# State-space layer with routed experts: expert rows gathered by on-chip token numbers, scan with its output product two chunks behind

**Trace summary.** One profiled execution on the slowest core, in us unless ns is written; L12 is line 12 of the kernel. 1 busy time (PEld: TensorE's weight loads), 2 busy tenths in 40 slices (PEclk: granted clock), 3 DMA queues, 4 the chain that ended last, 5 costly groups with the idle time before them and its releaser, 6 DMA issues.

```text
span 756.2 us, 10367 instructions; the slowest of 8 cores (742.7 to 756.2 us)
## 1 busy us (share of the span) xinstructions
PE 609.0 (81%) x3062; PEld 280.8 (37%) x3062; DVE 396.5 (52%) x407; ACT 350.5 (46%) x416; POOL 184.7 (24%) x244
## 2 busy tenths in 40 slices
PE   1669899739468868998799989994887887887885
PEld 1434344314123323443344434442443443433432
DVE  3578866514035444452333332356787687777761
ACT  3749875604144444654133200005556656656752
POOL 3796012365651301000000000004223223224210
PEclk9998999959779989999999999996999999999998
DMA  8937989896599999422899985749799898999801
GB/s 226 281 84 120 164 146 162 169 266 237 200 181 188 200 169 184 120 85 92 190 267 311 255 167 143 164 112 239 200 154 208 196 187 172 191 167 195 196 29 55
DMA packets 126196, 133.69 MB, mean 177 GB/s; under 512 B 82688, under 2 KB 91136, under 8 KB 125632
## 3 DMA queue, kind: packets, MB, share of 16 engines
q1 hardware_dynamic: 107936, 88.64, 48.9%
q0 software_dynamic: 18208, 44.39, 32.9%
HBM read 94.02 MB, written 45.61 MB: 185 GB/s over the span
## 4 chain that ended last, share of the span: by engine, by line
PE 30%; issue 21%; POOL 15%; ACT 11%; DMA 11%; DVE 4%; SPq 3%; DVEq 2%; ACTq 0%; POOLq 0%
PE PA L835 16%; POOL xsd L601 5%; ACT SQJ L1079 4%; PE PZ L748 4%; POOL WE L582 4%; ACT GGN L1095 4%; DMA XR<-x 4%; PE PA L731 3%; DMA WT<-wx 3%; POOL RMS L678 2%; DVE GG L1333 2%; ACT YB L1067 2%; DMA XTT<-xsd 2%; SPq L442 2%; DVEq L1332 2%
## 5 line engine op out<-in xcount | busy, mean ns | idle before, releaser
L1128 DVE SCALAR_TENSOR_TENSOR ACC<-XB,CF,ACC 128x1024 f32<-128x1024 bf16 x108 | 138.8, 1286 | 141.5 <-ACT ACC L979 132.3
L731 PE MATMUL PA<-XN,WT 128*128 128x512 bf16 x576 | 139.4, 396 | 16.0 <-DMA WT<-wx 13.3
L748 PE MATMUL PZ<-WZ,XN 128*128 128x512 bf16 x512 | 121.7, 391 | 37.1 <-DMA WZ<-wz 17.0
L835 PE MATMUL PA<-WE,XTT 128*128 x624 | 138.9, 385 | 6.5 <-issue 4.1
L920 PE MATMUL PZ<-WOUT,GTT 128*128 128x512 bf16 x512 | 115.9, 385 | 0.4 <-ACT GTT L1074 0.4
L1288 DVE CAST YST<-PA 128x1024 bf16<-128x1024 f32 x39 | 47.8, 1225 | 96.0 <-PE PA L835 92.4
L835 PEld LDWEIGHTS PA<-WE,XTT 128*128 128x128 bf16 x624 | 61.7, 99 | 83.4 <-issue 13.5
L731 PEld LDWEIGHTS PA<-XN,WT 128*128 128x128 bf16 x576 | 57.1, 101 | 90.3 <-issue 31.4
L748 PEld LDWEIGHTS PZ<-WZ,XN 128*128 128x128 bf16 x512 | 50.5, 100 | 104.2 <-issue 49.5
L996 ACT ACTIVATE ZST<-PZ 128x512 bf16<-128x512 f32 x64 | 36.8, 598 | 86.2 <-DMA szd<-ZST 40.1
L1067 ACT CAST YB<-PA 128x1024 bf16<-128x1024 f32 x32 | 32.1, 1003 | 92.3 <-PE PA L891 92.3
(11 more groups left out here) (129 smaller groups left out, 632.8 us busy)
## 6 DMA issues: line engine op xcount, KB each, us to landing
WE<-we POOLq DMA_DIRECT2D x64, 256.0 KB, 20.0
ysd<-YST SPq DMA_DIRECT2D x39, 256.0 KB, 3.6
XR<-x SPq DMA_DIRECT2D x16, 512.0 KB, 17.4
sxd<-SXF SPq DMA_DIRECT2D x32, 256.0 KB
szd<-ZST SPq DMA_DIRECT2D x64, 128.0 KB
WOS<-wo SPq DMA_DIRECT2D x16, 512.0 KB, 5.4
SZ<-szd SPq DMA_DIRECT2D x16, 512.0 KB
XC<-x SPq DMA_DIRECT2D x16, 512.0 KB, 4.7
```

The costliest lines, as they stand in the source:

```text
L731: li = e.matmul(PA[:, (n % 2) * 1024 + j * 512: (n % 2) * 1024 + (j + 1) * 512], WT[b][:, k * 128:(k + 1) * 128], XN[:, k * L + half * D + ...
L748: li = e.matmul(PZ[:, (u % 2) * 512:(u % 2 + 1) * 512], XN[:, k * L + c * 128:k * L + (c + 1) * 128], WZ[blk % 2][:, k * 512:(k + 1) * 512 ...
L835: li = e.matmul(PA[:, (s % 2) * 1024 + j * 512: (s % 2) * 1024 + (j + 1) * 512], XTT[s % 3][:, k * 128:(k + 1) * 128], WE[k][:, bass.ds(fi ...
L1128: li = e.scalar_tensor_tensor(ACC[b][:], XB[b][:, 4 - t:1028 - t], CF[:, C_CW + ft * 4 + t:C_CW + ft * 4 + t + 1], ACC[b][:], ALU.mult, AL ...
```

**Starting point.**

| what | value |
|---|---|
| time, median of 3 runs | 757.74 us (754.67 to 758.12) |
| profiled execution, its own time | 757.76 us |
| its span, slowest core | 756.2 us |
| first stage (projections, routing), TensorE done at | about 358 us |
| second stage (39 expert slots) | about 364 to 509 us |
| third stage (scan) to the end | about 509 to 756 us |
| busy TensorE, VectorE, ScalarE, GpSimd | 609.0, 396.5, 350.5, 184.7 us |
| TensorE waits in the first stage: WZ load, WT loads, ZST | 17.0, 13.3, 15.6 us |
| TensorE busy of 73 us, 436 to 509 | 69.32 us |

**Task.**

```python
xn = _layernorm(x)
# branch 1: a Mamba-2 layer (2048 inner channels, 32 heads, state 128)
z, xBC, dt = jnp.split(xn @ in_proj_w, ...)
xBC = silu(causal_conv4(xBC)); dt = softplus(dt + dt_bias)
state = state * exp(A * dt_t) + (x_t * dt_t) * B_t;  y_t = state . C_t     # scan over tokens
g = (y + x_part * D) * silu(z)
g = g * rsqrt(mean(g ** 2) + EPS) * norm_w
ssm = g @ out_proj_w
# branch 2: the two best of 8 experts for every token
w, sel = top_k(xn @ gate_w.T, 2);  w = softmax(w)
moe = sum over the two: w * (xn @ expert_w[sel].T)
return x + ssm + moe
```

**Modification.** The sorted copy in HBM is gone. The normalised tokens are stored once in token order (16 plain stores), VectorE builds one-hot rows and 32 small matmuls turn them into the token number of each slot row, and GpSimd gathers each slot's rows by these numbers. TensorE transposes the slot (8 transposes of 128x128) and ScalarE copies it to SBUF. The order of the weight loads in GpSimd's queue changes. In the scan the output product of chunk c-2, and on VectorE `expert_sum(c-1)` and `finish(c-2)`, now stand in iteration c. The z units have four store buffers instead of three. The diff, cut to its core:

```diff
-    xsd = nc.dram_tensor("xsd", [NSLOT * 128, D], BF16, kind="Internal").ap()
+    xnd = nc.dram_tensor("xnd", [L, D], BF16, kind="Internal").ap()
...
         z_mm = sem("z_mm")
         z_ev = sem("z_ev")
-        z_st = [sem("z_st%d" % i) for i in range(3)]
+        z_st = [sem("z_st%d" % i) for i in range(4)]
...
+            def store_tokens(c):
+                if c < 8:
+                    e.wait_ge(xn_act, c + 1)
+                elif c % 2:
+                    e.wait_ge(xn_act, 8 + (c - 7) // 2)
+                else:
+                    e.wait_ge(xn_pool, (c - 6) // 2)
+                e.dma_start(out=xnd[c * 128:(c + 1) * 128, :], in_=XNT[c][:]
+                            ).then_inc(xnd_st, 16)
...
+            for c in range(NCH):
+                store_tokens(c)
...
-            def slot_in(s):
-                b = s % 3
-                if s == 0:
-                    e.wait_ge(xs_sc, 16 * (NPAD + 32))
-                    e.wait_ge(xh_mm, NXU)
-                if s >= 3:
-                    e.wait_ge(e_mm, s - 2)
-                e.dma_start_transpose(out=v3(XTT[b][:], NK),
-                                      in_=xsd[s * 128:(s + 1) * 128, :]
-                                      ).then_inc(xs_ld[b], 16)
...
-            chunk_x(1)
             chunk_z(1)
+            chunk_x(2)
+            chunk_z(2)
...
-            def scatter(rows, at_):
+            def slot_in(s):
+                if s == 0:
+                    e.wait_ge(ids_ev, 2)
+                    e.wait_ge(xnd_st, 16 * NCH)
+                    e.wait_ge(xh_mm, NXU)
+                if s >= 3:
+                    e.wait_ge(st_tr, s - 2)
                 e.indirect_dma_start(
-                    out=xsd, out_offset=bass.IndirectOffsetOnAxis(
-                        ap=at_, axis=0),
-                    in_=XNT[rows][:], in_offset=None).then_inc(xs_sc, 16)
+                    out=XST[s % 3][:], out_offset=None, in_=xnd,
+                    in_offset=bass.IndirectOffsetOnAxis(
+                        ap=IDX[:, s:s + 1], axis=0)
+                ).then_inc(xs_ld[s % 3], 16)
...
-            for i in range(4):
-                expert(i)
+            expert(0)
+            expert(1)
             z_weights(1)
-            e.wait_ge(route, 1)
-            for c in range(NCH):
-                scatter(c, PU1[:, c:c + 1])
-                scatter(c, PU2[:, c:c + 1])
-            for j in range(NPAD):
-                scatter(j, PADU[:, j:j + 1])
+            expert(2)
+            expert(3)
+            e.wait_ge(xn_tr, NCH)
+            e.wait_ge(xnd_st, 16 * NCH)
+            expert(6)
+            expert(7)
             proj_weights(11)
             z_weights(2)
             expert(4)
             proj_weights(12)
             e.wait_ge(dec, 1)
-            e.wait_ge(route, 2)
+            e.wait_ge(ids_ev, 2)
             expert(5)
-            e.wait_ge(xs_sc, 16 * (NPAD + 32))
-            proj_weights(13)
-            expert(6)
-            proj_weights(14)
-            expert(7)
-            proj_weights(15)
+            for ft in range(13, 16):
+                proj_weights(ft)
             z_weights(3)
             proj_weights(16)
             proj_weights(17)
...
+            for s in range(NSLOT):
+                slot_in(s)
...
+            def slot_ids():
+                tp_wait(e, ("ids", 0))
+                dst = tpb(("ids", 0))[:, 0:80]
+                for g in range(4):
+                    e.wait_ge(hot, g + 1)
+                    for i in range(8):
+                        li = e.matmul(dst, HOTP[g % 2][:, i * 128:
+                                                       (i + 1) * 128],
+                                      HOTV[g % 2][:, i * 80:(i + 1) * 80],
+                                      start=(g == 0 and i == 0),
+                                      stop=(g == 3 and i == 7))
+                    li.then_inc(ids_mm, 1)
...
+            def slot_transpose(s):
+                e.wait_ge(xs_ld[s % 3], 16 * (s // 3 + 1))
+                tp_wait(e, ("slot", s))
+                dst = tpb(("slot", s), True)
+                for k in range(NK):
+                    li = e.transpose(dst[:, k * 128:(k + 1) * 128],
+                                     XST[s % 3][:, k * 128:(k + 1) * 128],
+                                     ident)
+                li.then_inc(st_tr, 1)
...
+            slot_transpose(0)
             for s in range(NSLOT):
+                if s + 1 < NSLOT:
+                    slot_transpose(s + 1)
                 slot_expert(s)
...
-            for c in range(NCH + 1):
-                if c < NCH - 1:
-                    p_half(c, 0)
-                if c < NCH:
-                    y_half(c, 0)
-                if c >= 1:
+            for c in range(NCH + 2):
+                for h in range(2):
+                    if c < NCH - 1:
+                        p_half(c, h)
+                    if c < NCH:
+                        y_half(c, h)
+                if 1 <= c <= NCH:
                     y_transpose(c - 1)
-                if c < NCH - 1:
-                    p_half(c, 1)
-                if c < NCH:
-                    y_half(c, 1)
-                if c >= 1:
-                    out_proj(c - 1)
+                if c >= 2:
+                    out_proj(c - 2)
...
+                if u >= 4:
+                    e.wait_ge(z_st[u % 4], 16 * (u // 4))
...
+            def slot_t_out(s):
+                e.wait_ge(st_tr, s + 1)
+                if s >= 2:
+                    e.wait_ge(e_mm, s - 1)
+                e.copy(XTT[s % 2][:], tpb(("slot", s), True)
+                       ).then_inc(st_ev, 1)
+
+            slot_t_out(0)
+            for s in range(NSLOT):
+                if s + 1 < NSLOT:
+                    slot_t_out(s + 1)
+                if 2 <= s < 18:
+                    out_weight(s - 2)
...
                     y_out(c, 0)
+                    y_out(c, 1)
                 if c >= 1:
                     yt_out(c - 1, 0)
                     yt_out(c - 1, 1)
                 if c < NCH:
-                    y_out(c, 1)
                     weigh(c)
...
+            def one_hot(g):
+
+                i8 = slice(g * 8, (g + 1) * 8)
+                e.drain()
+                e.tensor_tensor(v3(CMP[:], 8), inner(POSF[:, i8], 8, 40),
+                                mid(CF[:, C_J128S:C_J128S + 40], 8, 40),
+                                ALU.is_ge)
+                e.drain()
+                e.reduce_sum(SLOT[:, i8], v3(CMP[:], 8), axis=AX.X)
+                e.drain()
+                e.scalar_tensor_tensor(OFFS[:, i8], SLOT[:, i8], -128.0,
+                                       POSF[:, i8], ALU.mult, ALU.add)
+                e.tensor_tensor(v3(HIT[:], 8), inner(SLOT[:, i8], 8, 40),
+                                mid(CF[:, C_IOTS:C_IOTS + 40], 8, 40),
+                                ALU.is_equal)
+                if g >= 2:
+                    e.wait_ge(ids_mm, g - 1)
+                e.drain()
+                e.tensor_tensor(v3(HOTP[g % 2][:], 8),
+                                inner(OFFS[:, i8], 8, 128),
+                                mid(CB[:, B_IOT:B_IOT + 128], 8, 128),
+                                ALU.is_equal)
+                hv = v3(HOTV[g % 2][:], 8)
+                e.tensor_scalar(hv[:, :, 0:40], v3(HIT[:], 8),
+                                CF[:, C_IOTP:C_IOTP + 1], None, ALU.mult)
+                c0 = C_CHK + (g % 2) * 8
+                e.tensor_tensor(hv[:, :, 40:80], v3(HIT[:], 8),
+                                inner(CF[:, c0:c0 + 8], 8, 40), ALU.mult
+                                ).then_inc(hot, 1)
+
+            def ids_out():
+                e.wait_ge(ids_mm, 4)
+                ps = tpb(("ids", 0))
+                e.tensor_copy(IDF[:], ps[:, 0:40])
+                e.drain()
+                e.scalar_tensor_tensor(IDF[:], ps[:, 40:80], 128.0, IDF[:],
+                                       ALU.mult, ALU.add).then_inc(ids_ev, 1)
+                e.drain()
+                e.tensor_copy(IDX[:], IDF[:]).then_inc(ids_ev, 1)
...
+                if 13 <= n < 17:
+                    one_hot(n - 13)
+                if n == 17:
+                    ids_out()
...
-            for c in range(NCH + 1):
+            for c in range(NCH + 2):
                 if c < NCH - 1:
                     state_new(c, 0)
                 if c < NCH:
...
                 if c + 1 < NCH:
                     decay_x(c + 1)
                     skip_x(c + 1)
-                if c < NCH:
-                    expert_sum(c)
-                if c >= 1:
-                    finish(c - 1)
+                if 1 <= c <= NCH:
+                    expert_sum(c - 1)
+                if c >= 2:
+                    finish(c - 2)
```

More of the change, by code:

```diff
@@ L25 @@
 NSLOT = 39
-NPAD = 7
 EPS = 1e-5
@@ L42 @@
 C_IOTS = 354
[L43 to L47, removed]
+C_J128S = 394
+C_IOTP = 434
+C_CHK = 435
+C_MSEG = 451
+C_MAFT = 579
+C_MMID = 707
+C_END = 835
 B_ID = 0
@@ L52 @@
```

(125 more changed lines are left out.)

**Estimate beforehand.** The prediction took the scan to be bound by a loop of latencies, not a busy engine, and the second stage by TensorE. Its terms: 758 + 58 + 8 + 17 + 4 - 18 = 827 us, between 796 and 850.

**Effect.** Slower: a run takes 7.0% more time than it did.

The changed kernel takes 811.07 us (median of 4 runs) against 757.93 us in the same comparison: 1.0703 times as long, 95% interval 1.0646 to 1.076, so slower by 7.0%. The profiled execution took 810.35 us with a span of 808.8 us. In some executions the cores of one die run at a lower granted clock and take some per cent longer: the ratios leave these executions out, so the ratio is the number to read where a median holds one, and a profile that holds such cores is read on a core of the other die.

A forecast was written before the change was run, and what follows sets the result against it.

The forecast's parts named there:

- The weighting's wait: In the scan, squaring starts about 4.6 us later behind the weighting; net 3.9 us for each of 15 chunks, 58 us.
- transposes that leave the loop: In the scan, with the transposes out of the loop, about 1.1 us a chunk come back.
- a slower TensorE clock: In the scan, TensorE's longer idle time costs perhaps 0.4 us a chunk of slow clock.
- One output product more at the end: At the scan's end, one output product more stands behind the last transposes, about 8 us.
- The transposes in the second stage: On nearly always busy TensorE, eight transposes a slot add about 0.45 us, 17 us for 39 slots.
- The first product of the second stage: At the second stage's start, the first slot now waits for the last z store, 4 us.
- The first stage: The wait for WZ goes, but full DMA engines limit the gain: 18 us of some 46 off, possibly 0 to 45.

**Why the prediction was right, and what it missed.**

The main cause: the new order of the scan cost about 70 us (with the old scan in the otherwise changed kernel the time was 744.72 us, against 811.07 us), while the rest of the change gained about 16 us. Putting the output product two chunks behind is not what cost it. Two waits are, which the reordering made beside it. ScalarE's squaring (SQJ) stands behind a weighting, and the weighting waits for an expert sum that VectorE now does behind the gating of the chunk to be squared. And SyncE issues the loads of SX, the scan's input, behind the store of a finished chunk, which now comes a chunk later. With U1 double buffered and the loads issued one chunk earlier, both waits are gone and the kernel takes 731.95 us: 3.8% faster than before, and faster than with the old order of the scan.

The forecast was 827 us, between 796 and 850, and slower with a chance of 0.93. The direction, the place and one of the two mechanisms were right. Term by term:

- The weighting's wait. The forecast let the squaring start 4.6 us later, took back 1.1 us for transposes that leave the loop and added 0.4 us for a slower TensorE clock: 3.9 us a chunk, 58 us in all. The scan did lose 60.9 us from first to last squaring, but that the two agree is partly luck: a wait that was priced too high and one that was not foreseen nearly cancel. With the SX loads issued a chunk earlier, so that the weighting's wait acts alone, a chunk took 16.88 us on average against 14.30: 2.6 us a chunk, 39 us. The other 22 us came with the late loads. The 4.6 us were right (from the end of the gating to the squaring 4.66 us, 0.1 before). So were the transposes (from ScalarE's first copy of y to its second 2.31 us, 3.30 before) and the clock (0.85 us in about every second chunk, where two pairs of matmuls took 1.01 and 1.06 us instead of 0.59 each). The forecast left out what came back elsewhere: GpSimd's first step of the root fell from 1.30 to 0.23 us, because it no longer runs beside VectorE's expert sum, 1.1 us a chunk.
- The late SX loads were not in the forecast at all: this is the step that it missed. It followed the new order on TensorE, ScalarE and VectorE, and not on SyncE, whose list waits for them. SyncE loads chunk c+3 after it has stored chunk c-1, and that store waits for `finish(c-1)`, which moved from iteration c to c+1. The lead of the loads shrank by one chunk. The loads themselves did not become slower: on the slowest core they took 7.0 to 15.1 us from issue to landing before and 7.0 to 13.2 us after. In the changed kernel 6 chunks waited 20.3 us for SX; with the weighting's wait removed, 12 chunks waited 55.5 us and the time was still 4.0% above before.
- The two gains don't add. Removing the weighting's wait alone gained 23 us, removing the loads' wait alone 26 us (each uncertain by about 7 us), removing both 82 us. On one core of each kernel a chunk took 13.06 us without either wait, 16.88 with the weighting's alone, 16.62 with the loads' alone and 18.36 with both. That is 3.8, 3.6 and 5.3 us more, so here both together cost more than either and less than the sum. A late load also delays the expert sum behind it and so the weighting; a longer chunk in turn gives the loads more time, so that fewer are late. What the loads' wait costs alone differs by core: on four of the eight cores it was only 1.8 to 2.2 us a chunk, and there the two waits nearly add (5.3 to 6.0 us with both). The kernel's time is that of the slowest core. Had only one of the two been removed, it would have looked like a third of the cause.
- One output product more at the end, forecast at 8 us: 7.4 us (from the last squaring to the end 29.1 us, 21.7 before).
- The transposes in the second stage, forecast at 0.45 us a slot and 17 us in all, cost 9.8 us. A slot took 3.90 us, which is the 3.45 us of its products and the 0.45 us that was forecast (half of the 1.05 us read for 16 transposes would have been 0.53). But the slots before took 3.70 us (144.3 us for 39), not 3.45: TensorE had lost about 0.25 us a slot in waits (2.4 us in all for transposed rows, 4.1 us in which it waited for nothing that the profile shows) and at a clock of 0.98, and most of that is gone. The forecast added the new work and took nothing off.
- The first product of the second stage, forecast 4 us later because the first slot would now wait for the last z store: 2.1 us, and for another reason. TensorE's wait here for GT, which VectorE makes once the z stores have landed, was there before (3.4 us) and did not grow (3.3 us). New are the transposes of the first two slots (1.87 us), ahead of the first product, and ScalarE's copy of them.
- The first stage, forecast at 18 us gained out of a possible 45: 27.2 us. TensorE's 17.0 us wait for the z weights (WZ) went, and ScalarE's waits for z stores fell from 40.1 to 1.6 us; how much of that is the fourth buffer and how much the scatters that are gone, no run separates. TensorE still waited 17.5 us for the projection weights (WT); the longer of the two waits, 10.3 us, is for a tile issued right behind the weights of the two experts that were moved ahead. Not foreseen were 9.0 us in which TensorE stood for the one-hot rows: its small products stand in order ahead of the next projection, and the last two of the four groups of rows weren't ready.

The forecast came out 16 us too high, of which the first stage makes 9, the slots 7 and the boundary 2, while the scan was 3 us above.

**What to carry to other kernels.**

When a consumer is moved one iteration back in a software pipeline, go through every in-order list that waits for it or for what follows it: single buffers (here U1) and prefetches that stand behind its completion (here the SX loads) lose one iteration of lead, and each can turn into a loop of its own. Where two such waits hold one scan, removing either shows only a part of what both cost (here 23 or 26 of 82 us), so a test of one cause at a time needs the run with both removed beside it. Forecast a replaced stage from its measured pace (3.70 us a slot), not from its instructions alone, since the waits of the old way leave with it.

**What the runs showed of the hardware.**

GpSimd's addition on 128x1 elements took 1.30 us where VectorE was running the expert sum, which reads two inputs in SBUF, and ended with it (650.15 to 651.45 beside 650.08 to 651.36, in the kernel with U1 double buffered and the loads earlier). Where VectorE was running the state update, which reads PSUM, it took 0.23 us (653.56, in the changed kernel). In the kernel before, the first and the last of its 16 executions met no expert sum and took 0.24 and 0.22 us, the others 1.29 to 1.30 us. The Trainium skill, "SBUF — State Buffer", section "SBUF: two separate sides", says that VectorE and GpSimd share a pair of ports and that an instruction of VectorE with two SBUF inputs holds it to its end against a GpSimd instruction that reads SBUF; these durations agree with it.

TensorE's mean granted clock in the scan followed the gaps: 0.84 with the changed order (520 to 790 us), 0.99 with U1 double buffered and the loads earlier (520 to 690 us), though the work of a chunk is the same.

A load of SX (512 KB, transposed on the way from HBM) took 7.0 to 13.2 us from issue to landing (median 8.3) in the changed kernel, and its instruction held SyncE's list for 3.6 to 9.3 us. With U1 double buffered alone, where such a load is issued at the end of one chunk's work for the next chunk, 12 of 15 chunks waited for it; issued one chunk earlier, none did.
